# A causal mask as GpSimd selects behind the exponentials, queries and keys stored part by part, and the last attend of a step moved into the next one

## The chip, the cores and the metric

One core of one Trainium2 chip runs the whole program. Its engines are TensorE (PE; PEld is its weight loading), VectorE (DVE), ScalarE (ACT), GpSimd (POOL) and SyncE (SP), which issues most DMAs; the others can issue DMAs too. The metric is the device time of one execution in microseconds. Times inside a trace count from the start of its span.

## The reference

The input is x, 8 sequences of 256 tokens of 128 numbers, float32. A first layer multiplies the tokens of each sequence by a weight mixed for that sequence from low-rank factors, and passes them through a mixture of experts with two of eight experts per token. A second mixed weight turns the result into the hidden state of two transformer layers. Each of these does

```python
y = attention(ln(x))          # causal, 16 heads of 8, 256 tokens
att = einsum("bhqd,bhkd->bhqk", q, k) * hd ** -0.5
att = where(causal, att, -inf); att = softmax(att)
x = x + (att @ v) @ wo + bo
x = x + moe(ln(x))            # two of eight experts
```

with experts chosen per token in the first transformer layer and per sequence in the second. So the program holds two attentions and two mixtures by token, and ends in one by sequence.

## The kernel before

Time runs through these stages: a prologue up to 56 us; a mixture by token (39 tiles of 128 sorted tokens) up to 188; the loads and the combination of its two outputs per token, the second mixed weight, the first norm and the first projections up to 247; the first attention up to 384; routing and the second mixture up to 533; combination, norm and projections up to 584; the second attention up to 719; the mixture by sequence up to the end. All order is written by hand: each engine has its own program, and semaphores tie them.

**Attention in steps.** A step belongs to one batch b of 256 tokens. Three batches are in flight, in rings of RING = 3 buffers: while the step attends for b, it finds the row maxima for b+1 and projects queries and keys for b+2. Heads go in NG = 4 groups of HG = 4. On PE a step is, in this order: `project(b+2)` (L1379); maxima scores units 0 and 1 of b+1 (`scores`, L1395, query-major; a matmul with `mask_q`, L1398, adds the causal mask); `scores_T(b, 0)`, called T0 below (L1413, key-major; L1416 adds `mask_k`); units 2, 3; T1; unit 4; `attended_T`; unit 5; attend 0 (L1426, L1430); unit 6; T2; unit 7; `normal_T`; unit 8; attend 1; unit 9; `output`; units 10, 11; T3; attend 2; `maxima_T(b+1)` (L1463); attend 3. The maxima scores have two banks of PSUM, each freed by DVE's `reduce` (L1076) of the unit in it. A group's T is three tiles of 512 columns in three banks, freed by ACT's three exponentials (L669), whose results lie in `prob`, in two slots.

**Queries and keys as parts.** Each float32 query or key is held as three bf16 numbers (PARTS = 3) whose sum it is. DVE adds the bias (L1060, L1061), ACT takes part 1 (`part`, p1, L659), DVE the remainder (`rest`, L1066), ACT part 2 (p2, L662), DVE part 3 (`rest2`, L1070). SP stores all three to DRAM in one DMA of 384 KB (`queries_keys`, L351) when part 3 is there, waits for it, and loads from it the rows of `qp` and `kp`, six DMAs, in which the parts stand so that one matmul sums all products wanted. The row maxima go as two more rows into `qp` (`maxima`, L372), so that the key-major scores come out with their maximum subtracted.

**Around it on the other engines.** ACT in a step: p1, p2, the exps of T0, T1, T2, `normal_T`, the copy of attended rows 0 (`attended`, L675), exps of T3, `maxima_T`, the copy of attended rows 1. DVE: bias, reduce 0, rest, reduce 1, rest2, reduces 2 to 5, `normalize`, reduces 6 to 9, `residual`, reduces 10 and 11, `minus_max`. POOL copies the values of b+2 (L538). PE, DVE, ACT and POOL run steps 0 to 5 as a hardware loop of two turns of three steps. SP's program is unrolled; in the first attention it also loads the experts' weights of the next mixture (1 MB in each of steps 0 to 3) and its bias rows (2.5 MB in step 4), each behind `maxima(b+1)` of the step.

**The start of an attention.** `combine_loads` (L338) loads, for each of NBLK = 4 blocks of 512 tokens, the two expert outputs y0 and y1. In the first, ACT scales y0 by its gate (L639), DVE adds y1 times its gate (L1004), PE turns the result, DVE adds it to x (L1038), PE multiplies by the mixed weight, DVE adds a bias (L1041), each for all blocks before the next. In the second DVE does two multiply-adds per 128 tokens (L1014). Then follow `statistics` (L806), POOL's power (L486), `normal` (L817), the turns, projections and values. A DVE memset fills `kp` (L1001) once, between scatter and combine; POOL clears `vaug` and `oT` (L525 to L528) and adds an output bias to z (L533).

## Time and profile before

| | us |
|---|---|
| median of 3 runs | 815.04 (814.49 to 815.99) |
| profiled execution | 817.21 |
| its span | 815.4 |

Busy over the span: PE 635.6 us (78%), DVE 479.3 (59%), ACT 331.9 (41%), POOL 206.3 (25%). The mean granted clock of TensorE is 0.874. These are averages over stages with different limits; what the change can be worth is read from the two attention stages and their starts. In a timeline row, the number in brackets is how long the engine sat idle before, with what released it.

### The profile page before, as it was taken

The page shows a single profiled execution, that of the slowest core. Times are in us where ns is not written, and L with a number is a line of the kernel's source. Part 1 is how long each engine was busy: PE and PEld are TensorE (multiplying, and loading weights), DVE is VectorE, ACT ScalarE, POOL GpSimd, SP SyncE. Part 2 cuts the span into 40 slices and gives each one's busy share as a digit, 9 for nine tenths or more (in the row PEclk, how much of TensorE's full clock was granted, in tenths as well). Part 3 has the DMA queues.
Part 4 walks back from the last instruction along what each step waited for, and adds up shares of the span by engine and source line. Part 5 has one row for each costly group of instructions (what it writes and reads, how often), then busy time and mean ns, then how long its engine had stood idle before and what let it go on. Part 6 is the DMA issues. An engine that isn't in the chain of part 4 may idle for free.

```text
span 815.4 us, 15163 instructions
## 1 busy us (share of the span) xinstructions
PE 635.6 (78%) x4698; PEld 453.6 (56%) x4698; DVE 479.3 (59%) x1226; ACT 331.9 (41%) x658; POOL 206.3 (25%) x244
## 2 busy tenths in 40 slices
PE   4549999993468999978439998804699998856897
PEld 3526676663346656655416666603466665635775
DVE  5858888876766666634663333356766665551322
ACT  1114444443104565545116555502165555533452
POOL 1324566641340000001026776506000000110000
PEclk9559999996678999989559999965899999876999
DMA  7950111114033454610001111141232322004441
GB/s 240 358 159 27 41 43 43 41 37 114 6 99 74 128 153 132 191 34 28 27 17 40 51 53 50 36 114 49 70 81 77 79 64 60 2 1 129 144 138 55
DMA packets 64891, 66.91 MB, mean 82 GB/s; under 512 B 8697, under 2 KB 54881, under 8 KB 62881
## 3 DMA queue, kind: packets, MB, share of 16 engines
q1 hardware_dynamic: 59840, 55.94, 23.4%
q0 software_dynamic: 4992, 10.23, 4.6%
q8 instruction: 32, 0.52, 0.3%
q14 instruction: 27, 0.21, 0.1%
HBM read 51.02 MB, written 14.60 MB: 80 GB/s over the span
## 4 chain that ended last, share of the span: by engine, by line
PE 61%; DMA 12%; DVE 11%; SPq 6%; issue 5%; ACT 3%; POOL 1%; DVEq 0%; ACTq 0%; POOLq 0%; PEldq 0%
PE bank L1313 14%; PE bank L1333 8%; PE bank L1413 5%; DMA kp<-qk_dram 4%; PE bank L1395 4%; PE bank L1322 4%; PE bank L1573 4%; PE bank L1426 3%; PE bank L1582 3%; PE bank L1416 3%; DMA qk_dram<-arena 2%; PE bank L1398 2%; PE bank L1444 2%; DVE hn L821 2%; SPq L368 1%
## 5 line engine op out<-in xcount | busy, mean ns | idle before, releaser
L1076 DVE TENSOR_REDUCE arena<-bank 128x2 f32<-128x512 f32 (+1 forms) x192 | 127.4, 686 | 58.3 <-PE bank L1398 58.1
L669 ACT ACTIVATE arena<-bank 128x512 f32<-128x512 f32 x192 | 100.6, 599 | 75.9 <-PE bank L1416 75.5
L1395 PE MATMUL bank<-kp,qp 128*128 128x256 bf16 (+1 forms) x512 | 77.5, 257 | 21.2 <-DMA kp<-qk_dram 9.3
L1413 PE MATMUL bank<-qp,kp 128*128 128x256 bf16 (+1 forms) x512 | 74.3, 260 | 8.6 <-DMA qp<-mT 8.6
L1313 PE MATMUL bank<-arena,kp 128*128 x156 | 77.2, 619 | 1.6 <-issue 0.9
L1395 PEld LDWEIGHTS bank<-kp,qp 128*128 128x128 bf16 x512 | 40.1, 102 | 54.9 <-issue 20.8
L486 POOL TENSOR_TENSOR rstd<-var,half 128x4 f32<-128x4 f32 x20 | 22.0, 1098 | 181.2 <-DVE var L815 164.0
L1250 PE MATMUL bank<-ident,hn 128*128 128x128 f32 x80 | 19.2, 388 | 57.7 <-DVE hn L821 52.7
L964 DVE TENSOR_TENSOR arena<-bank,side 128x512 f32<-128x512 f32 x39 | 27.0, 692 | 62.5 <-PE bank L1313 62.5
L1416 PE MATMUL bank<-mask_k,ident_bf 128*128 128x256 bf16 (+1 forms) x192 | 62.7, 326 | 0.0
L1398 PE MATMUL bank<-mask_q,ident_bf 128*128 128x256 bf16 (+1 forms) x192 | 62.5, 325 | 0.0
L1413 PEld LDWEIGHTS bank<-qp,kp 128*128 128x128 bf16 x512 | 44.0, 103 | 27.0 <-DMA qp<-mT 10.8
L538 POOL COPY arena<-hn 128x128 f32 (+1 forms) x32 | 8.3, 294 | 194.3 <-PE bank L1430 186.4
L1333 PEld LDWEIGHTS bank<-wide,arena 128*128 128x128 f32 x312 | 39.6, 191 | 21.9 <-issue 21.6
L1333 PEld LDWEIGHTS bank<-arena,kp 128*128 128x128 f32 x312 | 40.8, 191 | 19.7 <-issue 19.6
L508 POOL DMA_INDIRECT y_dram<-kp,sidx x39 | 38.4, 986 | 49.9 <-DVE kp L979 49.9
L1313 PE MATMUL bank<-wide,arena 128*128 x78 | 44.1, 647 | 6.1 <-issue 4.8
L1250 PEld LDWEIGHTS bank<-ident,hn 128*128 128x128 f32 x80 | 13.0, 199 | 63.0 <-DVE hn L821 36.9
L502 POOL DMA_INDIRECT arena<-rows_dram,gidx x39 | 37.8, 969 | 35.4 <-DVE gidx L928 23.8
L502 POOL DMA_INDIRECT kp<-rows_dram,gidx x39 | 38.0, 975 | 33.9 <-DMA rows_dram<-hn 22.4
L508 POOL DMA_INDIRECT y_dram<-arena,sidx x39 | 38.4, 986 | 26.5 <-DVE arena L979 19.5
L1333 PE MATMUL bank<-wide,arena 128*128 x312 | 42.2, 278 | 1.5 <-ACT arena L620 1.5
(216 smaller groups left out, 1285.5 us busy)
## 6 DMA issues: line engine op xcount, KB each, us to landing
arena<-in_e_w SPq DMA_DIRECT2D x32, 256.0 KB, 2.8
qk_dram<-arena SPq DMA_DIRECT2D x16, 384.0 KB, 2.8
wide<-b_dram SPq DMA_DIRECT2D x1, 4096.0 KB, 12.1
arena<-y_dram SPq DMA_DIRECT2D x16, 256.0 KB, 4.8
wide<-in_e_w SPq DMA_DIRECT2D x16, 256.0 KB, 3.5
qp<-qk_dram SPq DMA_DIRECT2D x16, 192.0 KB
kp<-qk_dram SPq DMA_DIRECT2D x16, 192.0 KB
arena<-in_W1a SPq DMA_DIRECT2D x8, 256.0 KB, 7.1
```

What stands on the lines that cost most here:

```text
L502: pool.indirect_dma_start(xg[:, n % XG, :], None, rows_dram[m], bass.IndirectOffsetOnAxis(ap=gidx[:, n:n + 1], axis=0)).then_inc(gat[n % X ...
L508: pool.indirect_dma_start(y_dram[m], bass.IndirectOffsetOnAxis(ap=sidx[:, n:n + 1], axis=0), yt[:, n % YT, :], None).then_inc(sct[n % YT], 16)
L669: act.activation(prob[:, gr % 2, t * BLK:(t + 1) * BLK], bank[4 + t][:], ACT.Exp, scale=ATT_SCALE).then_inc(s.exp, 1)
L1076: dve.tensor_reduce(mmax[:, int(u >= 4), h:h + n], bank[2 + u % 2][:].rearrange("p (h k) -> p h k", h=n), AX.X, ALU.max).then_inc(s.red, 1)
L1313: pe.matmul(bank[2 * i + n % 2][:], xT[:, n % 2, :], w[:, bass.ds(expert[n], 1), :].rearrange("p a f -> p (a f)"), start=True, stop=True). ...
L1322: mm = pe.transpose(bank[4 + n % 2][:, c * P:(c + 1) * P], u[:, n % 2, c * P:(c + 1) * P], ident[:])
L1333: mm = pe.matmul(bank[7 if m == 0 else (7, 3)[n % 2]][:, 0:P], uT[:, n % 2, c, :], w2[:, bass.ds(e, 1), c, :].rearrange("p a d -> p (a d)" ...
L1395: pe.matmul(dst[:, j * keys:(j + 1) * keys], qp[:, r, h + t * P:h + (t + 1) * P], kp[:, r, h:h + keys], start=(j == 0), stop=False, skip_g ...
L1398: pe.matmul(dst[:].rearrange("p (h k) -> p h k", h=n)[:, :, keys - P:keys], ident_bf[:], mid(mask_q[:], n), start=False, stop=True, skip_g ...
L1413: pe.matmul(dst[:, j * width:(j + 1) * width], kp[:, r, h + kt * P:h + (kt + 1) * P], qp[:, r, h + kt * P:h + S], start=(j == 0), stop=Fal ...
L1416: pe.matmul(dst[:].rearrange("p (h k) -> p h k", h=n)[:, :, 0:P], ident_bf[:], mid(mask_k[:], n), start=False, stop=True, skip_group_check ...
L1573: mm = pe.matmul(bank[2 * (k % 2) + c // 2][:, (c % 2) * S:(c % 2 + 1) * S], w1s[:, k, c * P:(c + 1) * P], tok, start=True, stop=True)
```

## The change

Seven edits go together.

1. `mask_k` and its matmuls go. `scores_T` leaves its tiles unmasked, ACT exponentiates them, and POOL's new `causal(b, gr)` sets what lies above the diagonal to zero in `prob`, float32, by two selects of 128x512 per group: one behind exp 2 (the near key block of tiles 0 and 1), one behind exp 3 (tile 2). `attend` waits for both (`cut`). There are 64 selects per attention, and POOL's program of the steps is written out. POOL's output bias moves behind the first two `values`, and its clearing of `vaug` and `oT` ahead of the power.
2. The parts are stored one by one, 128 KB each, as they come, with a semaphore each; the loads behind each store are those it makes possible.
3. SP issues the experts' weights and bias rows behind `queries_keys(b+2)` and ahead of `maxima(b+1)`.
4. The start of an attention goes block by block: y1 is loaded by ACT's queue, ACT scales y0 in both layers, and combine, residual, hidden, statistics, normal and the first parts are interleaved on DVE, the turns and the mixed weight on PE. The memset of `kp` is split: 4864 columns ahead of the wait for the scatter, 1280 behind.
5. DVE's `rest2` stands right behind `rest`.
6. `attend(b, 3)` moves behind `project` of the next step; only the last step keeps it.
7. PE's steps 0 to 5 are written out instead of looped.

```diff
-        mask_k = sb("mask_k", [P, P], BF16)
...
+        YT_AT = sum(int(np.prod(shape)) for shape, dt in tile_bufs[:-1])
...
             def combine_loads(m):
...
                 for j in range(NBLK):
-                    for k in range(2):
-                        at = DUMP + N * k + BLK * j
-                        sp.dma_start(y_pairs[m][:, k, TB * j:TB * (j + 1), :],
-                                     y_dram[m][at:at + BLK, :].rearrange("(t p) d -> p t d", p=P)
-                                     ).then_inc(y_ld[j], 16)
+                    at = DUMP + BLK * j
+                    sp.dma_start(y_pairs[m][:, 0, TB * j:TB * (j + 1), :],
+                                 y_dram[m][at:at + BLK, :].rearrange("(t p) d -> p t d", p=P)).then_inc(y_ld[j], 16)
...
-                    sp.dma_start(qp[MROW:MROW + MROWS, r, :], qp[2 * 32:2 * 32 + MROWS, r, :]).then_inc(s.qk_ld, 16)
-                    sp.wait_ge(s.p3, l * PER["p3"] + a + 1)
-                    sp.sem_inc(g.carry_sp, 1)
-                    sp.dma_start(qk_dram[r].rearrange("n w d (h t) -> (d h) n w t", h=H), qks[:, r]
-                                 ).then_inc(s.qk_st, 16)
-                    sp.wait_ge(s.qk_st, l * PER["qk_st"] + 16 * (a + 1))
-                    sp.sem_inc(g.carry_sp, 1)
+                    for i, ready in enumerate((s.p1, s.p2, s.p3)):
+                        sp.wait_ge(ready, l * PER["p3"] + a + 1)
+                        sp.sem_inc(g.carry_sp, 1)
+                        sp.dma_start(qk_dram[r, i].rearrange("w d (h t) -> (d h) w t", h=H), qks[:, r, i]
+                                     ).then_inc(stored[i], 16)
+                        if i == 0:
+                            sp.dma_start(qp[MROW:MROW + MROWS, r, :], qp[2 * 32:2 * 32 + MROWS, r, :]
+                                         ).then_inc(s.qk_ld, 16)
                     for i in range(PARTS):
-                        n = PARTS - i
+                        sp.wait_ge(stored[i], l * PER["qk_st"] + 16 * (a + 1))
+                        sp.sem_inc(g.carry_sp, 1)
+                        n, m = PARTS - i, i + 1
...
-                        sp.dma_start(kp[to, r, :], qk_dram[r, 0:n, 1].rearrange("n d x -> d n x")
+                        to = slice(ROW_OF[PARTS - m], ROW_OF[PARTS - m] + HD * m)
+                        sp.dma_start(kp[to, r, :], qk_dram[r, 0:m, 1].rearrange("n d x -> d n x")
                                      ).then_inc(s.qk_ld, 16)
...
                         queries_keys(b + 2, (k + 2) % RING)
+                        if l == 0:
+                            for e in ((0, 1), (2, 3), (4, 5), (6, 7), (), ())[b]:
+                                expert_weights(1, e)
+                            if b == 4:
+                                bias_rows(1)
                     if more_b:
                         maxima(b + 1, (k + 1) % RING)
 
                 for b in range(B - 2):
                     step(b, b % RING, True, True)
-                    if l == 0:
-                        for e in ((0, 1), (2, 3), (4, 5), (6, 7), (), ())[b]:
-                            expert_weights(1, e)
-                        if b == 4:
-                            bias_rows(1)
...
             def attention(l):
                 s = att
-                power(norm1[l].var, norm1[l].rstd, l)
-                pool.wait_ge(moe[l].comb, NBLK * (l + 1))
-
+                if l == 1:
+                    for k in range(YT):
+                        pool.wait_ge(sct[k], 2 * SCT[k])
                 v = vaug.rearrange("p r k h s -> p (r k h) s")
                 pool.memset(v, 0.0).then_inc(s.vinit, 1)
...
+                power(norm1[l].var, norm1[l].rstd, l)
...
+                def causal(b, gr):
+
+                    near = prob[:, gr % 2, 0:2 * BLK].rearrange("p (h t) -> p h t", h=HG)[:, :, 0:P]
+                    far = prob[:, gr % 2, 2 * BLK:3 * BLK].rearrange("p (h t) -> p h t", h=HG)
+                    for n, v in ((2, near), (3, far)):
+                        pool.wait_ge(s.exp, l * PER["exp"] + T_FREE + SUNITS * b + 3 * gr + n)
+                        pool.affine_select(out=v, in_=v, compare_op=ALU.is_ge, fill=0.0, base=0,
+                                           pattern=[[0, HG], [1, P]], channel_multiplier=-1).then_inc(s.cut, 1)
+
+                for b in range(B):
+                    for gr in range(NG):
+                        causal(b, gr)
+                        if gr == 0 and b + 2 < B:
+                            pool.wait_ge(s.av, l * PER["av"] + PROB_FREE + NG * b)
+                            values(b + 2, (b + 2) % RING)
...
+                for j in range(NBLK):
+                    at = DUMP + N + BLK * j
+                    act.dma_start(y_pairs[m][:, 1, TB * j:TB * (j + 1), :],
+                                  y_dram[m][at:at + BLK, :].rearrange("(t p) d -> p t d", p=P)).then_inc(y_ld[j], 16)
...
+            dve.memset(keys[:, 0:YT_AT], TWO_ONES).then_inc(g.pad, 1)
+            for k in range(YT):
+                dve.wait_ge(sct[k], SCT[k])
+            dve.memset(keys[:, YT_AT:], TWO_ONES).then_inc(g.pad, 1)
...
                     if more_a:
                         rest(b + 2, (k + 2) % RING)
+                        rest2(b + 2, (k + 2) % RING)
                     if more_b:
                         reduce(b + 1, 1)
-                    if more_a:
-                        rest2(b + 2, (k + 2) % RING)
-                    if more_b:
                         reduce(b + 1, 2)
...
-                        pe.matmul(dst[:].rearrange("p (h k) -> p h k", h=n)[:, :, 0:P], ident_bf[:], mid(mask_k[:], n),
-                                  start=False, stop=True, skip_group_check=True).then_inc(s.t_mm, 1)
...
                 def attend(b, r, gr):
 
-                    pe.wait_ge(s.exp, l * PER["exp"] + T_FREE + SUNITS * b + 3 * gr + 3)
+                    pe.wait_ge(s.cut, l * PER["cut"] + 2 * (NG * b + gr + 1))
...
                         project(b + 2)
+                    if late:
+                        attend(b - 1, (k - 1) % RING, NG - 1)
                     maxima_scores(0, 1)
...
                     if more_b:
                         maxima_T(b + 1)
-                    attend(b, r, 3)
+                    else:
+                        attend(b, r, 3)
```

**DVE at the start of the first attention.** The names are those of tiles; `arena` is scratch, here y0, and `bank` is PSUM. Before:

```order
L1001 MEMSET kp 128x6144
L1004 SCALAR_TENSOR_TENSOR arena<-arena,pair 128x128 x16
L1038 TENSOR_TENSOR xTs<-xTs,bank 128x512 x4
L1041 TENSOR_TENSOR z<-bank,rows 128x512 x4
L809 BN_STATS stat<-z 128x6 x4
L812 BN_AGGR mv<-stat 128x2 x4
L815 TENSOR_SCALAR var<-mv 128x4
```

And now:

```order
L1055 MEMSET kp 128x4864
L1058 MEMSET kp 128x1280
L1018 SCALAR_TENSOR_TENSOR arena<-arena,pair 128x128 x8
L1026 TENSOR_TENSOR xTs<-xTs,bank 128x512
L1018 SCALAR_TENSOR_TENSOR arena<-arena,pair 128x128 x4
L1026 TENSOR_TENSOR xTs<-xTs,bank 128x512
L1031 TENSOR_TENSOR z<-bank,rows 128x512
L825 BN_STATS stat<-z 128x6 x4
L828 BN_AGGR mv<-stat 128x2 x4
L831 TENSOR_SCALAR var<-mv 128x4
L1018 SCALAR_TENSOR_TENSOR arena<-arena,pair 128x128 x4
L1031 TENSOR_TENSOR z<-bank,rows 128x512
```

All combines stood ahead of all residuals (into xTs), these ahead of all hidden rows (into z); now a block's statistics stand ahead of the last block's combine.

**DVE in a step,** from the bias of b+2 to the third reduce; line 1066 (1080 now) is `rest`, 1070 (1084) `rest2`. Before:

```order
L1060 TENSOR_SCALAR arena<-bank,cols 128x256
L1061 TENSOR_SCALAR arena<-bank,cols 128x256
L1073 REGISTER_ALU
L1076 TENSOR_REDUCE arena<-bank 128x4
L1066 TENSOR_TENSOR arena<-arena 128x512
L1076 TENSOR_REDUCE arena<-bank 128x4
L1070 TENSOR_TENSOR arena<-arena 128x512
L1073 REGISTER_ALU
L1076 TENSOR_REDUCE arena<-bank 128x4
```

And now:

```order
L1073 REGISTER_ALU
L1074 TENSOR_SCALAR arena<-bank,cols 128x256
L1075 TENSOR_SCALAR arena<-bank,cols 128x256
L1087 REGISTER_ALU
L1090 TENSOR_REDUCE arena<-bank 128x4
L1080 TENSOR_TENSOR arena<-arena 128x512
L1084 TENSOR_TENSOR arena<-arena 128x512
L1090 TENSOR_REDUCE arena<-bank 128x4
L1087 REGISTER_ALU
L1090 TENSOR_REDUCE arena<-bank 128x4
```

Reduce 1 stands behind `rest2` instead of ahead of it.

**PE at the end of a step and the start of the next,** with the semaphores waited for; the first two rows are `maxima_T`, the rows on line 1426 and 1430 (1475, 1479 now) attend 3. Before:

```order
L1463 MATMUL bank<-ident_bf,arena 32x128 [waits a_msp]
L1463 MATMUL bank<-ident_bf,arena 32x128
L1421 REGISTER_ALU
L1426 MATMUL bank<-arena 32x256 [waits a_vr,a_exp]
L1426 MATMUL bank<-arena 32x256 x3
L1430 MATMUL bank<-arena 32x128 x4
L1379 ISA [waits a_onT]
L1379 MATMUL bank<-hT,att_w 128x256
L1380 MATMUL bank<-hT,att_w 128x256
L1384 ISA
L1386 REGISTER_ALU [waits a_red]
L1395 MATMUL bank<-kp,qp 128x128 [waits a_mT,a_qk_ld]
```

And now:

```order
L1512 MATMUL bank<-ident_bf,arena 32x128 [waits a_msp]
L1512 MATMUL bank<-ident_bf,arena 32x128
L1430 MATMUL bank<-hT,att_w 128x256 [waits a_onT]
L1431 MATMUL bank<-hT,att_w 128x256
L1475 MATMUL bank<-arena 32x256 [waits a_vr,a_cut]
L1475 MATMUL bank<-arena 32x256 x3
L1479 MATMUL bank<-arena 32x128 x4
L1446 MATMUL bank<-kp,qp 128x128 [waits a_mT,a_qk_ld,a_red]
```

Attend 3 stands behind project, and waits for POOL's selects instead of ACT's exps.

## Rows read from the trace of the kernel before

**Rows 1.** Windows view: us, busy PE, PEld, DVE, ACT, POOL, granted clock, DMA share, GB/s.
```profile
604.00:620.00 16.00, 15.50 (x172) 10.70 (x168) 11.20 (x23) 9.11 (x18) 0.53 (x2) 1.00 0.29 78
```

**Rows 2.** Timeline of PE, second attention, step 1: start us, us, instruction [idle before].
```profile
603.27 0.64 PE L1426 MATMUL bank<-arena 128*32 128x256 f32 x8
...
604.06 0.70 PE L1379 MATMUL bank<-hT,att_w 128*128 x2
...
605.03 0.39 PE L1395 MATMUL bank<-kp,qp 128*128 128x128 bf16 x4
...
605.47 0.39 PE L1395 MATMUL bank<-kp,qp 128*128 128x128 bf16 x4
...
606.37 0.39 PE L1413 MATMUL bank<-qp,kp 128*128 128x256 bf16 x2 [0.30 <-DMA qp<-mT]
...
608.25 0.40 PE L1395 MATMUL bank<-kp,qp 128*128 128x128 bf16 x4 [0.17 <-DVE arena L1076]
...
610.22 0.38 PE L1395 MATMUL bank<-kp,qp 128*128 128x256 bf16 x2
...
619.60 0.64 PE L1426 MATMUL bank<-arena 128*32 128x256 f32 x8
```

**Rows 3.** Timeline of ACT, the same step.
```profile
604.20 0.60 ACT L675 ACTIVATE arena<-bank 128x512 f32<-128x512 f32 x1 [0.45 <-PE bank L1430]
606.24 0.63 ACT L659 ACTIVATE arena<-arena 128x512 bf16<-128x512 f32 x1 [1.44 <-DVE arena L1061]
...
617.97 1.57 ACT L669 ACTIVATE arena<-bank 128x512 f32<-128x512 f32 x3 [1.34 <-PE bank L1416]
```

**Rows 4.** Timeline of DVE, the same step.
```profile
608.29 0.69 DVE L1070 TENSOR_TENSOR arena<-arena 128x512 bf16<-128x512 f32 x1
608.89 1.28 DVE L1076 TENSOR_REDUCE arena<-bank 128x4 f32<-128x512 f32 x2
```

**Rows 5.** Groups of POOL by line and form, whole span: busy us, mean ns, idle before.
```profile
L533 POOL TENSOR_TENSOR z<-z,rows 128x512 f32<-128x512 f32 x8 | 9.9, 1267 | 0.0
...
L460 POOL TENSOR_SCALAR_AFFINE_SELECT mask_q<-mask_q 128x128 bf16<-128x128 bf16 x1 | 0.3, 285 | 0.0
```

**Rows 6.** Timeline of PE: marks of step 6, first and second attention.
```profile
348.11 0.64 PE L1426 MATMUL bank<-arena 128*32 128x256 f32 x8
...
369.78 0.64 PE L1426 MATMUL bank<-arena 128*32 128x256 f32 x8
...
686.18 0.64 PE L1426 MATMUL bank<-arena 128*32 128x256 f32 x8
...
704.74 0.64 PE L1426 MATMUL bank<-arena 128*32 128x256 f32 x8
```

**Rows 7.** Timeline of PE: two waits of the second attention, steps 3 and 6.
```profile
642.18 0.40 PE L1395 MATMUL bank<-kp,qp 128*128 128x128 bf16 x4 [1.38 <-DVE arena L1076]
...
690.75 0.61 PE L1413 MATMUL bank<-qp,kp 128*128 128x256 bf16 x2 [2.35 <-DMA qp<-mT]
```

**Rows 8.** Windows view, behind the second of these waits.
```profile
690.70:694.00 3.30, 3.25 (x20) 2.33 (x21) 0.05 (x1) 1.79 (x3) 0.00 (x0) 0.51 0.00 0
```

**Rows 9.** Windows view, first combine to last normal of each attention's start.
```profile
197.30:226.00 28.70, 14.25 (x64) 11.29 (x64) 23.24 (x81) 7.03 (x17) 8.36 (x7) 0.62 0.14 37
540.00:565.90 25.90, 5.02 (x16) 3.35 (x16) 22.52 (x88) 3.59 (x5) 8.38 (x7) 0.50 0.24 67
```

**Rows 10.** Timeline of DVE, normals ahead of the second attention.
```profile
561.00 1.11 DVE L821 TENSOR_SCALAR hn<-z,mv,rstd 128x128 f32<-128x128 f32 x4
...
562.62 3.26 DVE L821 TENSOR_SCALAR hn<-z,mv,rstd 128x128 f32<-128x128 f32 x4
```

**Rows 11.** Timeline of PE, project of step 0, first and second attention.
```profile
246.70 1.15 PE L1379 MATMUL bank<-hT,att_w 128*128 x2
...
584.50 1.03 PE L1379 MATMUL bank<-hT,att_w 128*128 x2
```

**Rows 12.** Timeline of ACT, step 3 of the second attention.
```profile
638.87 1.28 ACT L659 ACT_TABLE_LOAD   x1 [1.42 <-DVE arena L1061]
```

206 lines of the change are left out of this document (113 added, 93 removed).

## Prediction

> **What bounds the kernel now.** I read the attention stages first, because every part of the change lies in or just ahead of them: the windows view, then PE's timeline of one step, then ACT and DVE beside it. In 16 us of steady steps PE is busy 15.50, DVE 11.20, ACT 9.11 and POOL 0.53, at a granted clock of 1.00 [rows 1], so PE sets the pace there. The mask matmuls of the key-major scores overlap their neighbours, so their price is the pitch. Units 0 and 1 of the maxima scores, each of 512 score and 512 mask columns, start 0.44 us apart, at 605.03 and 605.47 [rows 2]. The key-major masks are 1024 columns per head group: 0.43, 1.7 per step of four groups, 28 us over 16 steps. That is the most they can be worth, and only if nothing else ends last.
>
> Take as mark of a step the start of the attend that follows maxima_T: 603.27 and 619.60, so a step is 16.33 us [rows 2]. Between them the reader should see four things: attend 3 and project take 0.79 + 0.97 (603.27, 604.06, 605.03); T0 (L1413) waits 0.30 for the maxima's DMA, 3.10 behind the mark; unit 3 of the maxima scores waits 0.17 for a DVE reduce, 4.98 behind the mark; T1 ends at 610.22, 1.97 after unit 3 starts. So even now a second chain runs as close as 0.17 us behind PE: project, DVE's bias add, ACT's p1 (606.24, 2.18 after project starts), DVE's rest, p2, rest2, with reduces between them.
>
> **The change, part by part.** *Steps 1 to 5.* Project now stands first and attend 3 of the step before behind it. PE reaches attend at 0.97 behind the mark and ends it at 1.76, as before; but ACT's copy of the attended rows stands ahead of p1 on ACT. Today it starts 0.93 after attend starts and takes 0.60 (604.20 against 603.27) [rows 2, 3]. It will start at 1.90 and end at 2.50; p1 starts at 2.55 (today 2.97; project alone, 0.79 earlier, would have allowed 2.18). From p1's start (606.24) to rest2's (608.29) are 2.05, and from rest2 to the next reduce 0.60 [rows 3, 4]; rest2 now goes ahead of reduce 1, so reduce 1 starts at 2.55 + 2.05 + 0.60 = 5.20, takes 0.64 (two in 1.28) and frees unit 3's bank at about 5.9. Unit 3 is 0.9 later than today, and PE waits for it: scores 0 and 1 end near 2.65, T0 still starts at 3.10, runs 0.66, unit 2 ends at 4.2, then 1.7 us idle. The removed mask of T0 and the moved attend are both spent in that wait.
> Behind unit 3 the gain is real. ACT's T0 exps now start at 4.6, before unit 3, so T1 no longer waits for them: it ends 0.44 + 0.66 = 1.10 after unit 3 instead of 1.97, gain 0.87. T2 gives its 0.43. At the end of the step DVE's last reduces and minus_max are nearly level with PE, so of T3's 0.43 I count 0.2. From T1's end to the mark today are 619.60 - 610.22 = 9.38 [rows 2]; after: 9.38 - 0.63 = 8.75. New period 5.9 + 1.10 + 8.75 = 15.75, a gain of 0.57 per step.
>
> *The select's price.* No 128x512 select is in the trace. Lower bound 0.29: the 128x128 select, if the other 384 columns cost nothing. Upper bound 1.27: the two-input 128x512 add, larger than the four times 0.285 = 1.14 that a select without any fixed part would take [rows 5]. I take 0.70, just under the middle, since a part of the 285 ns must be fixed. The two selects of a group follow exps 2 and 3, which end 0.5 apart. Today the last exps end at 617.97 + 1.57 = 619.54 [rows 3], level with the mark; with PE ahead of them by T3's part they end 0.17 behind it. The second select ends at 0.17 - 0.5 + 2 x 0.70 = 1.07, against PE's readiness at 0.97: 0.1 late, and each 0.1 on the select costs 0.2. That leaves 0.5 per step. For the other groups the selects have about 2 us of slack, since score units and a transpose stand between exps and attend; they cost nothing there, and without that cover would cost its own length, 0.7, per group. The GPSIMD Engine Reference of the Trainium skill, section "7. Performance pitfalls for Q7 kernels", puts a compare and select at 2.03 cycles an element where the loop is not unrolled, 1.03 where it is; my estimate from the first is 0.93 us a select, which would leave some 0.1 of gain in a steady step and give 797 in all. The 285 ns of 128 columns [rows 5] fit either figure.
>
> *Steps 0 to 5 together:* 6 x 0.5 = 3.0 per layer, 6.0 in all, before the clock.
>
> *Step 6* projects nothing, so the chain of parts is absent. Today it takes 18.56 us in the second layer and 21.67 in the first [rows 6]. The 3.1 more in the first I put down to the keys of batch 7, whose store and loads stand behind the 2.5 MB of bias rows on SP. With the rows issued a step's tail earlier, behind the loads for batch 6 and ahead of the maxima of batch 5, batch 7's loads no longer queue behind them; the maxima of batch 5 do, and their T0 has 2 us to spare before unit 3. In the second layer T0 waits 2.35 us and runs at half clock behind it [rows 7, 8]. From T0 on the work is 12.34 at full clock (704.74 - 690.75, less 1.65); less 4 x 0.43, plus 0.2 lost at the end, it is 10.8; T0 at 3.1 to 4.5 gives 13.9 to 15.3. I take 14.6: gains of 7.0 and 3.9. *Step 7:* 0.5 per layer, its ACT exps pacing it.
>
> *The start of the first attention.* DVE is busy 23.24 of the 28.70 us from its first combine to its last normal [rows 9], 2.15 of it only because four normals took 3.26 us instead of 1.11 while POOL's memset ran [rows 10], and that memset moves away. So 21.1 of work. It starts at 195.0, when the y rows land, since the first 4864 columns of the memset no longer wait for the scatter. With 4.5 for waits between PE and DVE, which interleaving leaves shorter than today's, the last normal ends at 220.6. In the second layer the first step's project starts at 584.50, 18.6 after that layer's last normal (562.62 + 3.26) [rows 10, 11]. That gives 239.2 against 246.70; I take 7.0. *Second attention:* DVE 22.52 [rows 9], less 2.15, less 16 multiplies of 0.28 that ACT takes over, plus four adds of 0.62: 18.4. From 540.0 with 2.8 for waits it ends at 561.2, not 565.9: 4.7. The y loads on ACT's queue and the stores by part I cost at nothing beside this: both are hidden by that DVE list, and if they were not, the keys would be late as they are now. Bounds of the two starts: nothing, if waits take it all back, and 14.
>
> *The clock.* PE's 1.38 us wait left the granted clock at full speed (0.40 for four matmuls); after 2.35 us the clock was 0.51 of 2.4 GHz for 3.3 us, its lower level of 1.2 GHz, and the work in it took twice as long: 1.65 lost [rows 7, 8]. The new wait of 1.7, with 0.45 just ahead of T0, lies between. In step 3 of each layer ACT's table load adds 1.28 [rows 12] and the wait becomes 3.0: those two will fall. Step 0 has such a fall today as well, near enough. Of the other eight steps I let two fall. Four falls: 6.6.
>
> **Sum.** First layer 7.0 + 3.0 + 7.0 + 0.5 = 17.5; second 4.7 + 3.0 + 3.9 + 0.5 = 12.1; less 6.6 for the clock: 23.0. The profiled execution took 817.2, so 794.2; the median shown is 815.04, 2.2 lower, so 792.0. About 0.2%, 1.6 us, is what a measurement of this kernel can tell from no change.
>
> **Rivals.**
> *Clock in every step:* all ten of steps 1 to 5 fall, 16.5 instead of 6.6: 802. For it: 1.7 and 0.45 together are near the 2.35 that fell. *Clock nowhere new:* 785.
> *A slow select:* at 1.27 the late attend comes 1.1 later in 12 steps, 13.7 us: 806. For it: the only 128x512 row of POOL. Against it: the single input.
> *The select and DVE in each other's way:* four normals took 3.26 beside a memset [rows 10]. If a select held rest or rest2 for its 0.7 in 12 steps: 800. Against it: by the times above rest runs at 3.2 to 3.9 and rest2 at 4.6 to 5.3, and the selects at 0 to 1.1 and from 5.6. SBUF — State Buffer of the Trainium skill, "Who interferes with whom", says that a DVE instruction with two SBUF inputs contends with a GpSimd instruction that reads SBUF, and that the later one blocks wholly; rest and rest2 are of that form.
> *Half the starts' gain lost to waits:* 798.
> *The other side, slower:* the wait before unit 3 leaves PE at half clock for longer than the 3.3 us seen. A fall costs half its length; 12 steps must give back 29.6, so it decides from 4.9 us per step on. At 5.5 in each: 817 to 818. Against it: the work behind unit 3 is dense, and full clock came back after 3.3.
> That the change does not remove the mask matmuls is excluded: the instruction order has none.
>
> **Numbers.** Forecast 0.52, its own range 784 to 798. Clock in every step 0.13, nowhere 0.08, slow select 0.10, DVE and select 0.04, half the starts 0.08, slower side 0.05. The range 781 to 806 leaves out the slower side, part of the slow select, and a select at its lower bound with both starts better. Faster by over 0.2%: 0.94; within: 0.01; slower: 0.05.
>
> **What would show it.** Right: no group of mask matmuls in the key-major scores; 128x512 selects of 0.6 to 0.8; marks 15.7 to 15.9 apart in steps without a fall; unit 3 waiting about 1.7 for DVE's reduce; PE reaching the late attend with little wait on POOL; step 6 near 14.6 in both layers; the first step's project near 239. Wrong: a select over 0.9, a clock near 0.5 behind unit 3 in most steps, or starts that move by less than 6 together.

## The result, and the profile after

The changed kernel takes 805.25 us (804.16 to 806.70, 4 runs) against 814.83 of the kernel before on the same chip: a ratio of 0.9881, interval 0.9862 to 0.9900. It is faster by 9.6 us. The forecast was 792.0, a gain of 23: the sign is right, less than half of the size is there, and the time lies just inside the upper end of the range. The profiled execution took 805.0, with a span of 803.2, 12.2 below the span before.

The stages, from one execution each, bounded by the same instructions in both: POOL's first gather and last scatter of each mixture, and the transposes of the maxima that end each step.

| stage | before | after | gain | forecast |
|---|---|---|---|---|
| up to the last scatter of mixture 1 | 188.50 | 187.38 | 1.1 | 0 |
| start of attention 1 | 57.88 | 49.10 | 8.8 | 7.0 |
| its steps 0 to 4 | 84.73 | 85.81 | -1.1 | |
| its step 5 | 16.70 | 22.16 | -5.5 | steps 0 to 5: -0.3 |
| its step 6 | 21.67 | 14.11 | 7.6 | 7.0 |
| step 7, next norm, routing, up to the first gather | 50.53 | 54.83 | -4.3 | 0.5 |
| mixture 2 | 113.38 | 113.30 | 0.1 | 0 |
| start of attention 2 | 50.79 | 46.64 | 4.2 | 4.7 |
| its steps 0 to 5 | 101.70 | 103.04 | -1.3 | -0.3 |
| its step 6 | 18.56 | 14.11 | 4.5 | 3.9 |
| step 7 up to the end | 110.96 | 112.72 | -1.8 | 0.5 |

So the starts and the sixth steps gave about what was forecast, and steps 0 to 4 of the first attention with steps 0 to 5 of the second lost 2.4, though their steady steps became shorter. Two places took back more: step 5 of the first attention, and both tails from step 7 on.

First the steady step, as in [rows 2]. PE's timeline of step 2 of the second attention, changed kernel:

```profile
610.65 0.70 PE L1430 MATMUL bank<-hT,att_w 128*128 128x256 f32 x2
...
611.71 0.64 PE L1475 MATMUL bank<-arena 128*32 128x256 f32 x8
...
613.84 0.83 PE L1464 MATMUL bank<-qp,kp 128*128 128x256 bf16 x8 [0.29 <-DMA qp<-mT]
...
616.52 0.40 PE L1446 MATMUL bank<-kp,qp 128*128 128x128 bf16 x4 [1.40 <-DVE arena L1090]
...
626.26 0.70 PE L1430 MATMUL bank<-hT,att_w 128*128 128x256 f32 x2
```

The step starts at project, 610.65, and the next at 626.26: 15.61 against 16.33. The late attend at 611.71 has no wait on POOL, T0 starts 3.19 behind the mark, unit 3 at 5.87 behind a wait of 1.40. The clock stayed full: four matmuls take 0.40, and in the windows view of the same step (us, busy PE, PEld, DVE, ACT, POOL, granted clock, DMA share, GB/s) PE is no longer always busy, 13.30 of 15.00 against 15.50 of 16.00 [rows 1]:

```profile
611.00:626.00 15.00, 13.30 (x158) 9.33 (x156) 11.34 (x23) 8.60 (x18) 4.74 (x11) 1.00 0.34 83
```

POOL's groups by line and form (count, busy us, mean ns, idle before) have the select that [rows 5] could only bound, at 0.635:

```profile
L553 POOL TENSOR_SCALAR_AFFINE_SELECT arena<-arena 128x512 f32<-128x512 f32 x128 | 78.2, 635 | 188.4 <-ACT arena L685 188.4
...
L545 POOL TENSOR_TENSOR z<-z,rows 128x512 f32<-128x512 f32 x8 | 9.8, 1259 | 0.0
```

Then the first of the two losses: PE in step 5 of the first attention, changed kernel.

```profile
325.03 0.38 PE L1449 MATMUL bank<-mask_q,ident_bf 128*128 128x512 bf16 x1
331.50 1.46 PE L1464 MATMUL bank<-qp,kp 128*128 128x256 bf16 x8 [6.09 <-DMA qp<-mT]
```

T0 waits 6.09 us for the maxima, two DMAs of 8 KB. In the chain of waits of that stretch (start, us, what) the maxima's own DMA is the long piece:

```profile
323.16 0.56 SPq L381
...
323.77 7.68 DMA qp<-mT
```

It takes 7.68 us from issue to landing (in step 6 it takes 1.88). The 2.5 MB of bias rows, issued from 318.01 on, are what SP issued next before it, on the same queue. Behind the wait PE is at the lower clock, 0.50 in the windows view:

```profile
331.50:335.00 3.50, 3.50 (x21) 2.57 (x22) 0.99 (x2) 1.57 (x3) 1.62 (x4) 0.50 0.26 83
```

The second loss is read on POOL and DVE behind step 7. POOL's timeline, changed kernel (L487 is the power that turns variances into reciprocal deviations):

```profile
370.35 1.22 POOL L553 TENSOR_SCALAR_AFFINE_SELECT arena<-arena 128x512 f32<-128x512 f32 x2 [1.65 <-ACT arena L685]
371.53 2.04 POOL L487 TENSOR_TENSOR rstd<-var,half 128x4 f32<-128x4 f32 x2
375.27 1.03 POOL L487 TENSOR_TENSOR rstd<-var,half 128x4 f32<-128x4 f32 x1 [1.69 <-DVE var L831]
```

and DVE's beside it:

```profile
368.98 0.42 DVE L1116 TENSOR_TENSOR z<-z,bank 128x256 f32<-128x256 f32 x1 [3.17 <-PE bank L1505]
372.68 1.12 DVE L837 TENSOR_SCALAR hn<-z,mv,rstd 128x128 f32<-128x128 f32 x4 [3.28 <-POOL rstd L487]
```

DVE is ready for the next norm at 369.40 and waits 3.28 us for the first of two powers whose variances had been there since 359.9 and 361.3. In the second attention it waits 3.28 us in the same place. In the kernel before POOL ran the same two powers at the start of step 7, as soon as their variances were there:

```profile
370.68 1.04 POOL L486 TENSOR_TENSOR rstd<-var,half 128x4 f32<-128x4 f32 x1 [37.66 <-DVE var L815]
372.06 1.01 POOL L486 TENSOR_TENSOR rstd<-var,half 128x4 f32<-128x4 f32 x1 [0.35 <-DVE var L815]
```

Now they stand behind eight selects in POOL's program, the last of which cannot run before the last exponentials.

### The profile page after: what moved, and what is told of

It is laid out like the page before. It is cut to its first block, busy times and chain, and to the rows that moved or that the text cites. A ratio compares the mean times of both kernels' runs of the same rounds, so it can differ in the third digit from the quotient of the medians.

```text
span 803.2 us, 14698 instructions
## 1 busy us (share of the span) xinstructions
PE 609.2 (76%) x4506; PEld 438.9 (55%) x4506; DVE 475.8 (59%) x1215; ACT 335.2 (42%) x674; POOL 282.6 (35%) x370
## 4 chain that ended last, share of the span: by engine, by line
PE 61%; DVE 16%; DMA 7%; issue 6%; ACT 6%; POOL 3%; SPq 1%; ACTq 0%; DVEq 0%; POOLq 0%; PEldq 0%
PE bank L1358 13%; PE bank L1378 8%; PE bank L1446 5%; PE bank L1464 5%; PE bank L1628 4%; PE bank L1367 4%; PE bank L1637 3%; DMA qp<-mT 3%; PE bank L1475 3%; DVE arena L1090 3%; PE bank L1449 3%; PE bank L1493 2%; ACT arena L685 2%; DVE hn L837 2%; PE bank L1295 2%
## 5 line engine op out<-in xcount | busy, mean ns | idle before, releaser
L553 POOL TENSOR_SCALAR_AFFINE_SELECT arena<-arena 128x512 f32<-128x512 f32 x128 | 78.2, 635 | 188.4 <-ACT arena L685 188.4
L1446 PE MATMUL bank<-kp,qp 128*128 128x256 bf16 (+1 forms) x512 | 79.6, 261 | 22.5 <-DVE arena L1090 18.5
L1464 PE MATMUL bank<-qp,kp 128*128 128x256 bf16 (+1 forms) x512 | 59.6, 263 | 18.9 <-DMA qp<-mT 18.0
L1464 PEld LDWEIGHTS bank<-qp,kp 128*128 128x128 bf16 x512 | 46.0, 105 | 34.8 <-DMA qp<-mT 23.4
L487 POOL TENSOR_TENSOR rstd<-var,half 128x4 f32<-128x4 f32 x20 | 21.9, 1100 | 77.7 <-DVE var L831 61.3
L1358 PE MATMUL bank<-wide,arena 128*128 x78 | 44.4, 652 | 5.8 <-issue 4.9
L1475 PE MATMUL bank<-arena 128*32 128x256 f32 x512 | 40.9, 391 | 6.2 <-POOL arena L553 6.2
L624 ACT ACTIVATE arena<-arena 128x512 f32<-128x512 f32 x39 | 24.6, 630 | 45.7 <-DVE arena L980 45.7
```

The lines of the kernel that those rows point to most:

```text
L553: pool.affine_select(out=v, in_=v, compare_op=ALU.is_ge, fill=0.0, base=0, pattern=[[0, HG], [1, P]], channel_multiplier=-1).then_inc(s.cu ...
L1358: pe.matmul(bank[2 * i + n % 2][:], xT[:, n % 2, :], w[:, bass.ds(expert[n], 1), :].rearrange("p a f -> p (a f)"), start=True, stop=True). ...
L1446: pe.matmul(dst[:, j * keys:(j + 1) * keys], qp[:, r, h + t * P:h + (t + 1) * P], kp[:, r, h:h + keys], start=(j == 0), stop=False, skip_g ...
L1464: mm = pe.matmul(dst[:, j * width:(j + 1) * width], kp[:, r, h + kt * P:h + (kt + 1) * P], qp[:, r, h + kt * P:h + S], start=True, stop=True)
L1475: pe.matmul(bank[7][SLOT * j:SLOT * (j + 1), (gr % 2) * S:(gr % 2 + 1) * S], vaug[:, r, 0, HG * gr + j, :], prob[:, gr % 2, j * S:(j + 1) ...
```

## The experiments

All are the changed kernel with the edit shown. Ratios are to the kernel before on the same chip; 0.002 of ratio is 1.6 us, and the change itself is 0.9881.

One thing bears on all differences from the change. Step 1 of its two attentions took 17.35 and 17.34 us in its profile, with a fall of the clock. In the profiles of the runs below that keep both the selects and the late attend, step 1 took 15.3 to 16.0, also where the edit acts only later. So up to 3.4 us of a gain over the change may be this, and not the edit.

**Bias rows behind everything.**

```diff
-                            if b == 4:
-                                bias_rows(1)
                     if more_b:
                         maxima(b + 1, (k + 1) % RING)
+                    if l == 0 and b == 5:
+                        bias_rows(1)
```

> The changed kernel with one edit: the bias rows of the second mixture are issued in step 5 of the first attention, behind the loads for batch 7 and the maxima of batch 6, instead of in step 4 ahead of the maxima of batch 5. Theory A (part of the missing gain lies in step 5, whose T0 waits 6.09 us for maxima that stand behind 2.5 MB of bias rows): step 5 falls from 22.2 to 15.9 us or a little above, step 6 stays near 14.1, the time falls by 5 to 6.5 against the change, to about 799. Rival (the maxima of batch 5 are late for another reason, as those of steps 1 are with 3.5 us instead of 1.9): step 5 stays above 20, the time within 1.6 of 805.2. Second rival (the rows then delay step 6 in place of step 5): step 5 near 16, step 6 near 20, about 805.

Measured: 798.33, ratio 0.9803 (0.9763 to 0.9843), 6.4 us below the change by the ratios. Step 5 took 15.62, step 6 14.12. T0's wait in step 5 is 0.48 (PE's timeline):

```profile
324.30 0.83 PE L1464 MATMUL bank<-qp,kp 128*128 128x256 bf16 x8 [0.48 <-DMA qp<-mT]
```

Theory A holds: the rows, not the DMA itself, made the wait.

**Bias rows where they were.** The same line, at `b == 4`, behind the maxima.

> The changed kernel with the bias rows put back behind the maxima of batch 5 in step 4, as in the kernel before; experts' weights stay where the change puts them. Theory A (the wait is moved from the keys of batch 7 to the maxima of batch 5 by the place of these rows, and nothing is won by it): step 5 near 16, step 6 back to 19 to 21, the time within 2 of 805.2. Rival (the stores part by part have already taken the keys of batch 7 ahead of the rows, so that the move was not needed): step 5 near 16 and step 6 near 14, the time near 799.

Measured: 803.50, ratio 0.9884 (0.9831 to 0.9936): no difference. Step 5 took 15.62 and step 6 21.00. PE waits in step 6 as in the kernel before, ahead of the first score of batch 7, and the granted clock behind the wait is 0.50; the profile names no releaser, and by the program this score waits for the keys of batch 7:

```profile
343.24 0.58 PE L1446 MATMUL bank<-kp,qp 128*128 128x128 bf16 x4 [4.70 <-issue]
```

So this part of the change traded 6.9 us in step 6 for 6.5 in step 5, and won nothing; the gain lies in a third place for the rows, behind both.

**POOL's power ahead of step 7's selects.**

```diff
+                n2 = prep[l + 1]
                 for b in range(B):
+                    if b == B - 1:
+                        power(n2.var, n2.rstd, 1 - l, (0, 1))
                     for gr in range(NG):
                         causal(b, gr)
...
-            power(prep[1].var, prep[1].rstd, 1)
+            power(prep[1].var, prep[1].rstd, 1, (2, 3))
```

> The changed kernel with POOL's power of the first two blocks of the next norm moved ahead of the eight selects of step 7, as early as its variances are there, in both attentions. Theory B (behind step 7 DVE's normal waits 3.28 us for a power that stands behind the last selects on POOL): from the last attend of the first attention to the first gather of the next mixture some 4 us less, from the last attend of the second to the end 1.5 to 2 less, the time about 5 to 6 below the change, near 799.5. Rival (the norm waits for the attends anyway, POOL is only the last of several): within 1.6 of 805.2.

Measured: 789.11, ratio 0.9681 (0.9631 to 0.9731), 16 us below the change by the ratios. The first tail fell from 54.83 to 49.08, the second from 112.72 to 107.47: 11.0 together. POOL's timeline has the powers in the gap ahead of T0's selects, so they cost the selects nothing:

```profile
356.08 1.03 POOL L487 TENSOR_TENSOR rstd<-var,half 128x4 f32<-128x4 f32 x1 [0.27 <-DVE var L834]
357.46 1.01 POOL L487 TENSOR_TENSOR rstd<-var,half 128x4 f32<-128x4 f32 x1 [0.35 <-DVE var L834]
359.51 1.23 POOL L553 TENSOR_SCALAR_AFFINE_SELECT arena<-arena 128x512 f32<-128x512 f32 x2 [1.04 <-ACT arena L688]
```

and DVE's normal follows its residual with no wait:

```profile
366.61 0.42 DVE L1119 TENSOR_TENSOR z<-z,bank 128x256 f32<-128x256 f32 x1 [3.67 <-PE bank L1508]
366.95 1.11 DVE L840 TENSOR_SCALAR hn<-z,mv,rstd 128x128 f32<-128x128 f32 x4
```

Theory B names the place rightly and priced it at half: it compared the tails with those before, but without its masks step 7 itself had become shorter, and the queue ate that too. With the powers first the tails are 1.5 and 3.5 below those of the kernel before. The rest, some 5 us, lies mostly in steps 1 and 3 of both attentions (step 3 took 17.04 and 17.46 here, 18.54 and 18.81 in the change's profile), where the two profiles differ in where the clock fell. In the first attention these steps come ahead of everything that the edit moves, so there it is not the edit's; for the second that isn't shown.

**Masks back on PE.** The 192 mask matmuls are back in the key-major scores, the selects go, and

```diff
-                    pe.wait_ge(s.cut, l * PER["cut"] + 2 * (NG * b + gr + 1))
+                    pe.wait_ge(s.exp, l * PER["exp"] + T_FREE + SUNITS * b + 3 * gr + 3)
...
-                        causal(b, gr)
```

> The changed kernel with the key-major mask matmuls back on PE and no selects on POOL; the attend waits for the exponentials. All else as changed. Theory A and B together (the masks are worth about 0.8 us per step behind unit 3 of the maxima scores, and the selects cost 6 us at the two tails): the steady step goes from 15.6 to 16.3 to 16.6, 8 to 10 us more over the steps, the tails win back 6 to 6.5: 807 to 809. Rival (the selects stretch every step by holding back the late attend): the steady step shortens or stays at 15.6, and the time goes to 799 or below.

Measured: 806.35, ratio 0.9871 (0.9814 to 0.9928), not to be told from the change. The steady step is 16.71 instead of 15.62, so the selects in place of the masks are worth 1.1 us per step, a little more than the 0.7 to 1.0 expected; the two tails took 50.59 and 110.01 instead of 54.83 and 112.72, 7.0 less. Over all steps 0 to 6 the selects had won 6.9. The exchange that names the change thus came to nothing in it: what the steps won, POOL's queue took back at the tails.

**Reduce 1 back ahead of rest2.**

```diff
                         rest(b + 2, (k + 2) % RING)
-                        rest2(b + 2, (k + 2) % RING)
                     if more_b:
                         reduce(b + 1, 1)
+                    if more_a:
+                        rest2(b + 2, (k + 2) % RING)
+                    if more_b:
                         reduce(b + 1, 2)
```

> The changed kernel with DVE's reduce 1 back ahead of rest2, as in the kernel before. Theory C (the wait of 1.40 us ahead of unit 3 of the maxima scores is made by the order on ACT and DVE: reduce 1 stands behind rest2, though DVE idles 0.69 between rest and rest2, in which reduce 1 would fit): unit 3 starts near 4.6 behind the mark instead of 5.9, T1 is then paced by the exponentials, the steady step goes from 15.6 to 15.0, and the falls of the clock in step 3 go or shrink: 7 to 11 us less than the change, 794 to 798. Rival (the later store of part 3 makes the keys late): step as now or longer, within 1.6 of 805.2 or above.

Measured: 792.57, ratio 0.9760 (0.9693 to 0.9828), 9.9 us below the change. Steady steps are 14.87 to 15.00. DVE's timeline shows why (the mark is at 597.79):

```profile
600.92 0.69 DVE L1080 TENSOR_TENSOR arena<-arena 128x512 f32<-128x512 f32 x1
601.53 0.68 DVE L1090 TENSOR_REDUCE arena<-bank 128x4 f32<-128x512 f32 x1
602.31 0.69 DVE L1084 TENSOR_TENSOR arena<-arena 128x512 bf16<-128x512 f32 x1
```

Reduce 1 fills the time in which rest2 waits for part 2 anyway; unit 3 starts at 602.27, 4.48 behind the mark, with no wait, and rest2 starts where it would. So theory C holds for the order on DVE. The edit that put rest2 first bought nothing and cost 0.6 to 0.75 per step.

**ACT's steps written out.** Its hardware loop of two turns becomes six steps in the program, in the same order.

```diff
-                        if l or not isinstance(a, int):
+                        if l or a >= 2:
...
-                with act.Fori(0, (B - 2) // RING) as i:
-                    for k in range(RING):
-                        step(RING * i + k, k, True, True)
+                for b in range(B - 2):
+                    step(b, b % RING, True, True)
```

> The changed kernel with ACT's steps 0 to 5 written out instead of looped, in the same order. Theory C: the table load of 1.28 leaves the chain ahead of part 1 in steps 0 and 3; step 3 falls from 18.6 to 15.6, or to 17.3 where the clock falls for another reason; 3 to 7 us less than the change, 798 to 802; the steady step stays at 15.6. Rival (the load only moves into the chain at another place, ahead of the first exponentials): step 0 longer by 1.3 and step 3 as said, 802 to 804.

Measured: 793.00, ratio 0.9766 (0.9698 to 0.9833), 9.4 us below the change, more than the 3 to 7 expected. Step 3 took 15.62 and 15.71, the clock full, and step 0 16.38 and 16.58 instead of 18.68 and 19.77. One table load per attention is left, where part 2 is done and the exponentials begin; ACT's timeline of step 0:

```profile
241.07 0.63 ACT L678 ACTIVATE arena<-arena 128x512 bf16<-128x512 f32 x1 [0.76 <-DVE arena L1079]
241.72 1.28 ACT L685 ACT_TABLE_LOAD   x1
243.01 3.05 ACT L685 ACTIVATE arena<-bank 128x512 f32<-128x512 f32 x6
```

The four loads ahead of part 1 in steps 0 and 3 had cost 1.28 each and a stretch at the lower clock; these four steps are 11.5 shorter together between the two profiles.

**ACT's copy between the parts.** ACT written out as above, and the copy of the attended rows between parts 1 and 2 of the step behind.

```diff
                         part(b + 2, (k + 2) % RING, 0)
+                    if b:
+                        attended(b - 1, 1)
+                    if more_a:
                         part(b + 2, (k + 2) % RING, 1)
...
-                    attended(b, 1)
+                    else:
+                        attended(b, 1)
```

> The changed kernel with ACT's copy of the attended rows moved between parts 1 and 2 of the step behind it, where ACT idles 0.76; ACT's steps are written out for it, so that the table of the exponential is loaded once per attention and no longer twice ahead of part 1. Theory C: part 1 starts 0.5 earlier, unit 3 as much, the steady step goes from 15.6 to 15.1, 6 us over 12 steps; the table's 1.28 leaves the chain in steps 0 and 3, another 3 to 6: 793 to 797. Rival (the late attend, not ACT, holds unit 3): the steady step stays at 15.6, and only the table's part shows, 800 to 802.

Measured: 791.61, ratio 0.9755 (0.9673 to 0.9837): the time of ACT written out alone. The steady step is 15.58. Theory C's part for ACT falls here. ACT's timeline has part 1 where it was wanted, 2.08 behind the mark at 600.53 instead of 2.48,

```profile
602.61 0.63 ACT L675 ACTIVATE arena<-arena 128x512 bf16<-128x512 f32 x1 [1.60 <-DVE arena L1078]
603.15 0.58 ACT L691 ACTIVATE arena<-bank 128x512 f32<-128x512 f32 x1
604.36 0.63 ACT L678 ACTIVATE arena<-arena 128x512 bf16<-128x512 f32 x1 [0.63 <-DVE arena L1083]
```

but DVE's rest starts no earlier, since it stands behind reduce 0, which waits 0.46 for unit 0:

```profile
603.03 0.69 DVE L1093 TENSOR_REDUCE arena<-bank 128x4 f32<-128x512 f32 x1 [0.46 <-PE bank L1452]
603.64 0.68 DVE L1083 TENSOR_TENSOR arena<-arena 128x512 f32<-128x512 f32 x1
```

Two things ended together there, ACT's copy with part 1 and DVE's reduce 0, and taking one away showed the other.

**Attend 3 back at the end of its step.**

```diff
-                    if late:
-                        attend(b - 1, (k - 1) % RING, NG - 1)
...
                     if more_b:
                         maxima_T(b + 1)
-                    else:
-                        attend(b, r, 3)
+                    attend(b, r, 3)
```

> The changed kernel with attend 3 back at the end of its step, behind the maxima's transposes and ahead of the next project, as in the kernel before. Theory D (the late attend is there to hide the selects of the last group): PE waits about 1 us for the selects in every step, with project, parts and unit 3 as much later: steady step 16.5 to 17.2 instead of 15.6, 11 to 19 us over 12 steps, more with the clock: 816 to 828. Rival (ACT's copy, which then comes before project's part 1 is ready, costs nothing, so that unit 3 moves less): steady step 15.6 to 16.0, 805 to 810.

Measured: 814.58, ratio 1.0022 (0.9985 to 1.0058), 11.5 us above the change by the ratios. Most steady steps took 17.11 to 17.18, 1.5 more. PE waits for the selects, and longer than the change's 1.41 ahead of unit 3, as in step 4 of the second attention:

```profile
653.09 0.64 PE L1475 MATMUL bank<-arena 128*32 128x256 f32 x8 [0.84 <-POOL arena L553]
659.53 0.40 PE L1446 MATMUL bank<-kp,qp 128*128 128x128 bf16 x4 [2.35 <-DVE arena L1090]
```

With the selects the late attend is worth 1.5 us per step; what it is worth with masks wasn't run.

**The start in stages.** All combines, residuals and hidden rows of the first attention one kind after the other on DVE and PE; the rest as changed.

```diff
                 if l == 0:
-                    combine(0, 1)
-                    residual0(0)
-                    combine(0, 2)
-                    residual0(1)
-                    hidden(0)
-                    known(0)
...
+                    for j in range(1, NBLK):
+                        combine(0, j)
+                    for j in range(NBLK):
+                        residual0(j)
+                    for j in range(NBLK):
+                        hidden(j)
```

> The changed kernel with the start of the first attention back in stages on DVE and PE: all combines, then all residuals, then all hidden rows, then statistics, normals, project and parts; the two-queue y loads, the split memset and POOL's earlier clearing stay. Theory E (the gain of 8.8 us in that stage comes mostly from the interleaving): last scatter to the first maxima's transposes 53 to 55 us instead of 49.1, 4 to 6 us more in all, 809 to 811. Rival (it comes from the clearing that no longer blocks DVE, 2.15, the split memset and the loads of the keys): 49 to 51, within 1.6 of 805.2.

Measured: 807.63, ratio 0.9945 (0.9921 to 0.9969), 5.2 us above the change. The stage took 54.81 instead of 49.10, so 5.7 of its 8.8 come from the interleaving. The other 3 are the split memset, the loads and POOL's clearing together; these weren't taken apart.

**Four edits together.** Bias rows behind everything, powers first, ACT written out, reduce 1 ahead of rest2.

> The changed kernel with four edits together: bias rows in step 5 behind everything, POOL's power of two blocks ahead of step 7's selects, ACT's steps written out, DVE's reduce 1 back ahead of rest2. Theory (the four waits are separate and add): from 805.2 less 6 to 7, less 11 at the tails, less 4 to 5 for the table loads, less 8 for the order on DVE, less what clock falls go away: 768 to 775. Rival (they hide one another, as when a shorter step 5 or tail gives back the clock elsewhere): 778 or above.

Measured: 770.36, ratio 0.9486 (0.9455 to 0.9517). This is 5.1% below the kernel before and 4.0% below the change. The expected range holds. By their own ratios the four edits gave 6.4, 16.3, 9.4 and 9.9 us, 42 together; 32 remain. The 3.4 us of step 1, which all four profiles lack, would be counted four times in the 42 and once in the 32, and would account for the 10 between them; this is worked out from one profile each. Steps 2 and 4 took 14.87 in both attentions, the others of steps 1 to 5 up to 15.45, and in the windows view PE is at full clock and busy 14.30 of 14.80:

```profile
597.60:612.40 14.80, 14.30 (x160) 9.52 (x160) 11.17 (x23) 8.95 (x19) 5.24 (x11) 1.00 0.33 84
```

**And the copy, with rest first.**

```diff
                         project(b + 2)
+                    if more_a:
+                        rest(b + 2, (k + 2) % RING)
                     if more_b:
                         reduce(b + 1, 0)
+                        reduce(b + 1, 1)
                     if more_a:
-                        rest(b + 2, (k + 2) % RING)
                         rest2(b + 2, (k + 2) % RING)
                     if more_b:
-                        reduce(b + 1, 1)
                         reduce(b + 1, 2)
```

> As the run with four edits, and ACT's copy between parts 1 and 2, with DVE's rest ahead of reduce 0. Theory F (moving the copy alone gave nothing since rest then stood behind reduce 0, which waits for unit 0 at 2.5 us behind the mark; with rest first, part 2 ends 0.4 earlier, and with it the exponentials that pace T1): steady step 0.3 to 0.4 below that of the four edits, 3 to 5 us less. Rival (unit 2 then waits for reduce 0, or the exponentials wait for T0's maxima, and nothing is left of it): the same time within 1.6.

Measured: 771.47, ratio 0.9497 (0.9472 to 0.9523). The steady step fell to 14.53 as theory F has it, 0.34 less, but the time did not follow, as its rival has it: steps 1 took 15.67 and 15.76, and the first tail 49.22 instead of 47.55. No version beats the four edits for sure.

**The four edits with masks on PE.**

> As the run with four edits, but the key-major mask matmuls stand on PE again and no selects on POOL. Theory G (with POOL's queue and the order on ACT and DVE mended, the selects are worth what they save on PE behind unit 3, some 1.1 us per step as without the four edits): steady step 15.9 to 16.2 instead of 14.87, tails as long or longer by step 7's masks, 14 to 18 us more than the four edits, 784 to 789. Rival (T1 is paced by the exponentials, which start only behind part 2, and hides its masks, so that less than half is left): steady step under 15.4, 779 or below.

Measured: 788.18, ratio 0.9684 (0.9638 to 0.9730), 16 us above the four edits by the ratios. Most steady steps took 15.74 to 15.94. With POOL's queue and DVE's order mended, the selects are worth about 0.9 us per step and a shorter step 6 and 7; theory G holds.

## Why the prediction was off

Against the profiled execution the forecast was 23.0 and the trace shows 12.2. By the prediction's own parts:

- *The two starts*, 11.7 forecast, 13.0 measured. The interleaving is shown by the start in stages to be the larger part of the first; the second wasn't taken apart.
- *Step 6*, 10.9 forecast, 12.1 measured. In the second attention a part of it is luck: the wait of 2.35 ahead of T0 and the lower clock behind it [rows 7, 8] stood on a maxima DMA of 3.36 us, which took 1.88 in the changed kernel, and nothing in the change aims at that.
- *The steady step*, 15.75 forecast, 15.83 with the late attend's 0.1 behind the selects, 15.62 measured; the select 0.70 taken, 0.635 measured, so that the late attend waits for nothing. The place of the wait, unit 3 behind DVE's reduce, is right, 1.40 instead of 1.7. Its account was incomplete: the forecast had ACT's copy alone setting part 1 and rest, and reduce 0 on DVE ended at the same moment.
- *The clock*, four falls forecast, and four seen in the profile in steps 1 and 3 of each attention, beside those of steps 0 and that of step 5 of the first attention. Step 3's are the forecast ones: unit 3 waited 2.73 and 3.16 there, the load included, and its matmuls behind took 0.61. Step 1's are not: T0 waited 1.95 and 1.92 for maxima DMAs of 3.5 us, which no term of the prediction has. So the count of four came out half by luck. The wait of 1.40 ahead of unit 3 never lowered the clock, as the 1.38 of before [rows 7].
- *Step 5 of the first attention.* This step of the working failed: "the maxima of batch 5 do, and their T0 has 2 us to spare before unit 3". The direction was seen, and the length was not worked out: 2.5 MB ahead of the maxima made their DMA 7.7 us long instead of 1.9, and T0's wait 6.09, with a stretch at the lower clock behind it. It cost 5.5 us; the run with the rows behind everything gave them back.
- *Step 7 and the tails.* This step failed too: "Step 7: 0.5 per layer, its ACT exps pacing it". The prediction priced the selects where PE waits for them and never followed POOL's own program past the last of them. The next norm's powers stand there, and DVE waits for them. Forecast 1.0, measured -6.1; by the experiment the queue's whole cost is 11.0.

The last two parts miss by 5.5 and 7.1 us, more than the whole difference of 10.8; the parts that came out better give the rest back. Of the rivals, "the clock in every step" and "a slow select" are refuted by the trace. The rival of the select and DVE in each other's way shows once, in step 0 of the second attention, at a price of 0.4.

On rest2, the prediction counted its new place as given and noted that reduce 1 comes later by it, without asking whether DVE idled between rest and rest2. The order of the kernel before held the answer: reduce 1 stood between them.

## What to carry to other kernels

When work moves to an engine that was idle, read that engine's program to its end: whatever stood behind the idle time now stands behind the new work, and its reader may be far from the change. When a transfer is issued earlier, name what it is put in front of, and price that wait by the bytes ahead of it. And where one wait is removed without effect, look for a second that ended at the same moment, before dropping the theory of the first.

## What the hardware showed that was not expected

*The select.* 128x512 in float32 took 0.635 us against 0.285 for 128x128 in bf16 [rows 5]: 0.91 ns for each further column, if the type makes no difference. The GPSIMD Engine Reference of the Trainium skill, section "7. Performance pitfalls for Q7 kernels", gives 2.03 cycles an element for a compare and select that is not unrolled and 1.03 for one that is; at the 1.2 GHz of that page I estimate 1.69 and 0.86 ns from them. The 0.91 of the trace lies near the second; which loop this select runs isn't shown.

*A small DVE operation beside a select.* In step 0 of the second attention DVE's last small operation of the maxima, 0.19 us elsewhere, took 0.59; DVE's timeline:

```profile
592.46 0.59 DVE L1098 SCALAR_TENSOR_TENSOR arena<-arena 128x32 bf16<-128x32 f32 x1 [0.22 <-DVE arena L1096]
```

A pair of selects had started on POOL at 592.37, and the first ended at about 593.0. Every run with the selects has it in this step, at 0.59. SBUF — State Buffer of the Trainium skill, "Who interferes with whom", says that a DVE instruction with two SBUF inputs and a GpSimd instruction that reads SBUF exclude one another; this one has two, and the row agrees. In the other steps that select starts 0.10 to 0.19 us behind this operation, which takes 0.19, and neither gets longer.

*The maxima's DMA.* The two DMAs of 8 KB took 1.88 us from issue to landing in most steps where T0 waited for them, and 3.5 in step 1 of both attentions and in step 5 of the second, as 3.36 in step 6 of the second attention before. In the second attention SP had issued no large transfer shortly ahead of them. But the list of DMA queues (packets, MB, share) has something else in that time. In step 1 of the second attention, from the first issue to the landing, 593.97 to 598.10:

```profile
q1 hardware_dynamic: 336, 0.15, 12.7%
q8 instruction: 1, 0.02, 2.1%
```

One packet of 16 KB moved on a queue whose kind the profile calls instruction. Step 5 has one too, and the six other steps of this attention have none on q8. Over the second attentions of all 14 profiles, 28 of the 112 pairs of maxima DMAs took over 2.6 us from first issue to landing, and such a packet starts within 27 of these; it starts within 1 of the 84 shorter ones. So the longer DMAs go with the program's own instructions coming in. That these make them longer is likely and was not tested.

*Waits of one length, two clocks.* Behind a wait of 2.35 us ahead of T0 the granted clock was 0.51 in the kernel before [rows 7, 8]. With attend 3 at the end of its step PE also waited 2.35 us, ahead of unit 3 in step 4 of the second attention, and there the clock was 1.00 in the 9.5 us behind. So the length of a single wait did not tell whether the clock would fall.
